# Block 2 of a graph and attention kernel: helper steps, value products and the convolution placed one per unit, normalization moved between engines

## The edit

- The value products of a quarter are done one of eight steps per unit from unit 10 on, in place of two lumps of four steps.
- The steps in BESIDE are placed anew; a convolution half is four steps in four units; each half of the second feed-forward product is two. What follows ln2 (names in POST_B) runs one batch later than before; the last batch has a table of its own that does it for two batches.
- The attention output is divided by its row sums in another way: GpSimd spreads the reciprocals to 128x1024, TensorE transposes these (rt0, rt1), and VectorE multiplies them with the transposed output. Before, the output was transposed, divided, and transposed back (or0, or1, ot0, ot1).
- All low halves of the transposes are evacuated by VectorE; before, ScalarE did 12 of 32. VectorE does it directly after the minimum, TensorE its transposes directly after the scores, before helper steps.
- ln1's scaling and relu go from ScalarE to GpSimd, and the applying of the norms (lng, ln2, ln3) from VectorE to GpSimd, except for the first or last batch. The norm's mean is subtracted as it is; VectorE adds epsilon.

```diff
+    0: ([], ["x2t0", "ln1_stats0"]), 1: (["x2t1"], ["w10", "ln1_stats1"]), 2: ([], ["w11", "ln1_mv", "ln1_relu"]),
+    3: ([], ["w12"]), 4: ([], ["w13"]), 5: (["h1t0"], ["gelu"]), 6: (["h1t1"], ["g0"]), 7: ([], ["g1"]),
+    8: ([], ["w20a", "gsplit"]), 9: ([], ["w20"]), 10: ([], ["w21a", "gmid", "rden"]), 11: ([], ["w21", "x1b"]),
+    12: ([], ["ag0a", "ln3_stats0"]), 13: ([], ["ag0b", "ln3_stats1"]), 14: ([], ["ag0c", "ln3_mv"]), 15: ([], ["ag0", "ln3_apply"]),
+    16: (["rt0"], ["rt1"]), 17: ([], ["ag1a", "lng_stats0"]), 18: ([], ["ag1b"]), 19: ([], ["ag1c"]), 20: ([], ["ag1"]),
+    21: ([], ["wo0", "lng_stats1"]), 22: ([], ["wo1", "lng_mv", "lng_apply"]), 23: ([], ["ln2_stats0"]), 24: ([], ["ln2_stats1"]),
+    25: ([], ["lng_relu", "keep"]), 26: (["x1t0"], ["x1t1"]), 27: ([], ["q0"]), 28: ([], ["q1", "qstack", "ln2_mv", "ln2_apply"]),
+    29: ([], ["k0"]), 30: ([], ["k1", "kstack"]), 31: (["v0"], ["v1"]),
...
-AV_AT = (10, 12)
-
-LO_BY_SCALAR = (1, 9, 12, 14, 23, 25, 26, 27, 28, 29, 30, 31)
-COPY_AT = 12
+AV_AT = 10
+COPY_AT = AV_AT + T
...
+        def apply_pool(c, n, k, rows_, done):
+
+            L = ln[c]
+            hold(L["rstd_done"], n * 2 + k + 1)
+            for t in range(T):
+                ins = nc.gpsimd.tensor_scalar(rows_[:, t, :], rows_[:, t, :], L["mv"][:, t, 0:1], L["rstd"][:, t:t + 1],
+                                              ALU.subtract, ALU.mult)
+            ins.then_inc(done, 1)
...
+            if s == "ln1_relu":
                 L = ln["next"]
                 hold(L["rstd_done"], n * 2 + 1)
-                nc.gpsimd.tensor_tensor(L["nmr"][:, :], L["nm"][:, :], L["rstd"][:, :], ALU.mult).then_inc(nmr_done, 1)
+                for t in range(T):
+                    ins = nc.gpsimd.tensor_scalar(h1x[:, t, :], h1x[:, t, :], L["mv"][:, t, 0:1], 0.0, ALU.subtract, ALU.max)
+                ins.then_inc(h1_sub, 1)
+                hold(h1_sub, n * 1)
+                for t in range(T):
+                    ins = nc.gpsimd.tensor_scalar(h1x[:, t, :], h1x[:, t, :], L["rstd"][:, t:t + 1], 0.0, ALU.mult, ALU.add)
+                ins.then_inc(h1_done, 2)
...
+                if s in ("rt0", "rt1"):
+                    cols = slice(HALF * k, HALF * (k + 1))
+                    if k == 0:
+                        hold(oT_done, (n + 1) * (T // QT))
+                    hold(aux_ready, value)
+                    nc.vector.tensor_tensor(fT[:, cols], bank, oT[:, cols], ALU.mult).then_inc(aux_free, 1)
...
                 for u in range(UNITS):
                     low_unit(bt, u)
+                    if bk != 0 or u >= 2:
+                        evac_lo(*late(bt, u, 2))
                     aside(0, u)
-                    if (bk != 0 or u >= 2) and late(0, u, 2)[1] not in LO_BY_SCALAR:
-                        evac_lo(*late(bt, u, 2))
                     aside(1, u)
...
                     if u % 2 == 0:
                         scores_pair(bt, u, par)
-                    aside(0, u)
                     if bk != 0 or u >= 2:
                         transpose_unit(*late(bt, u, 2))
-                    for half, at in enumerate(AV_AT):
-                        found = quarters(u, at)
-                        if found and not (found[1] and bk == 0):
-                            q, ago = found
-                            values_half(bt - ago, q, par if ago == 0 else 1 - par, half)
+                    aside(0, u)
+                    ago, q, j = quarter_at(u, AV_AT)
+                    if not (ago and bk == 0):
+                        values_step(bt - ago, q, (par + ago) % 2, j, None if bk == 0 else start)
                     aside(1, u)
```

More of the change, by code:

```diff
@@ L297, in statistics, with moments @@
             L = ln[c]
-            i = n * 2 + k
             for t in range(HT * half, HT * (half + 1)):
                 ins = nc.vector.bn_stats(L["stats"][:, t, :], src[:, t, :])
[L301 to L306, removed]
+            if half == 1:
+                ins.then_inc(L["stats_done"], 1)
+        def moments(c, n, k):
+            L = ln[c]
+            i = n * 2 + k
             hold_dve(L["stats_done"], i + 1)
@@ L328, in dve_step @@
                 statistics("next", n, 0, h1x, k)
+            if s == "ln1_mv":
+                if not isinstance(n, int) or n > 0:
+                    hold_dve(lng_applied, n * 1)
+                moments("next", n, 0)
+                if isinstance(n, int) and n == 0:
+                    L = ln["next"]
+                    hold_dve(L["rstd_done"], 1)
+                    nc.vector.scalar_tensor_tensor(out=L["nmr"][:, :], in0=L["mv"][:, :, 0], scalar=-1.0, in1=L["rstd"][:, :],
+                                                   op0=ALU.mult, op1=ALU.mult).then_inc(nmr_done, 1)
             if s == "gsplit":
@@ L345, in dve_step @@
                 statistics("next", n, 1, gf, k)
-            if s in ("lng_apply0", "lng_apply1"):
-                apply("next", n, 1, gf, k, lng_applied)
-                if isinstance(n, int) and n == 0 and k == 1:
+            if s == "lng_mv":
+                hold_dve(h1_done, n * 2 + 2)
+                moments("next", n, 1)
+            if s == "lng_apply" and isinstance(n, int) and n == 0:
+                    apply("next", n, 1, gf, lng_applied)
                     nc.vector.wait_ge(lng_applied, 1)
@@ L392, in pe_step @@
             if s in ("ag0a", "ag1a"):
-                bank_free(value + 1)
+                bank_free(value)
                 if s == "ag0a":
@@ L532, in lists @@
                 steps = [s for u in range(T) for half in AUX1_LAST[u] for s in half] + TAIL1
-                banked = [s for s in steps if (s in BANKED and s not in POST2)
+                banked = [s for s in steps if (s in BANKED and lag_of(s) < 0)
                           or s in ("pw0", "pw1", "norm", "last", "nd", "ot0", "ot1", "fo0", "fo1")]
@@ L998, in _ @@
                 if s in PREP2:
-                    P2.dve_step(s, 0, value or base(B - 1) + order.index("ag1") + 1)
+                    P2.dve_step(s, 0, base(B - 1) + order.index(AFTER[s]) + 1 if s in AFTER else value)
             dve.wait_ge(off_ready, 2 * T)
@@ L1230, in block2 @@
         PER = len(BANKED)
[L1231 to L1242, removed]
+        PREPS = len([s for s in BANKED if lag_of(s) < 0])
@@ new lines, in block2, with beside, value @@
+        LATE = len([s for s in BANKED if lag_of(s) == 2])
+        def beside(bt, bk):
+            if bk == B - 1:
+                table = {u: BESIDE_LAST.get(u, ([], [])) for u in range(UNITS)}
+            else:
+                keep = lambda s: bk is None or bk >= lag_of(s)
+                table = {u: [[s for s in half if keep(s)] for half in BESIDE[u]] for u in range(UNITS)}
+            order = [s for u in range(UNITS) for half in table[u] for s in half if s.rstrip("'") in BANKED]
+            start = (0, PREPS)[bk] if bk in (0, 1) else bt * PER - (PER - PREPS) - LATE
+            def value(s):
+                name = s.rstrip("'")
+                name = PART_OF.get(name, AFTER.get(name, name))
+                return start + order.index(name + s[len(s.rstrip("'")):]) + 1 if name in BANKED else None
+            return table, order, start, value
@@ L1244, in block2 @@
         P2 = Preparation(nc, banks, shared, prep, aux_ready, aux_free, held_pool, held_dve, held_pe)
         def batches(eng, body):
-            body(0, 0, 0)
-            with eng.Fori(0, (B - 2) // 2) as i:
-                for k in (1, 2):
+            for bt in (0, 1):
+                body(bt, bt % 2, bt)
+            with eng.Fori(0, (B - 4) // 2) as i:
+                for k in (2, 3):
                     body(i * 2 + k, k % 2, None)
-            body(B - 1, (B - 1) % 2, B - 1)
+            for bt in (B - 2, B - 1):
+                body(bt, bt % 2, bt)
@@ L1253, in bank_of @@
         def bank_of(s, n):
-            spare = isinstance(n, int) and n == B - 1 and s[-1] in "13"
+            spare = isinstance(n, int) and n == B - 1 and PART_OF.get(s, s)[-1] in "13"
             return banks[:, 0, :] if spare else aux
@@ L1288, in step @@
                     hold(x1_done, n * 1 + 1)
+                    if not isinstance(n, int) or n > 1:
+                        hold(x1_back, n * 16 - 16)
                     sp.dma_start(rows(kept_dram[par]), h1x[:, :, :]).then_inc(x1_kept, 16)
@@ L1303, in swap_halves, with post_step @@
                     sp.dma_start(dst[a:a + 2 * HD, :], src[b:b + 2 * HD, :]).then_inc(swap_in, 16)
-            def post_step(s, n, value):
+            def post_step(s, n, value, par):
+                if s == "x1b":
+                    if value is not None:
+                        hold(aux_free, value)
+                    sp.dma_start(x1b, rows(kept_dram[par])).then_inc(x1_back, 16)
                 if s == "ln3_stats0":
@@ L1320, in body @@
             def body(bt, par, bk):
-                table, order = beside(bk)
+                table, order, start, value = beside(bt, bk)
                 if bk != B - 1:
```

(100 more changed lines are left out.)

232 lines of the change are left out of this document (113 added, 119 removed), and 14 rows, old and new, of tables (BESIDE, BESIDE_LAST).

## The program it belongs to

```python
h = jnp.maximum(_layernorm(x), 0.0)
x = x + _L0_gnn_ref(h, adj, ...)              # block 1
h = jnp.maximum(_layernorm(x), 0.0)           # block 2: ln1
xp = einsum('mn,bnf->bmf', 2*L/lam_max - I, h)
x1 = relu(_layernorm(xp @ Wc + bc, g1, be1)) + h          # "lng"
q, k, v = x1 @ Wq, x1 @ Wk, x1 @ Wv                       # 4 heads of 32
scores = where(adj > 0, q @ k.T / sqrt(32), -1e9)
o = (softmax(scores) @ v) @ Wo + bo
x2 = _layernorm(x1 + o, g2, be2)                          # ln2
m = gelu(x2 @ W1 + b1) @ W2 + b2
x = x + _layernorm(x2 + m, g3, be3)                       # ln3
```

## The kernel as it stood

| | |
|---|---|
| time, median of 3 | 1381.7 us (1380.61 to 1384.31) |
| profiled execution, its own time | 1381.81 us |
| its span | 1380.0 us |
| TensorE matmul busy | 1173.2 us (85%) |
| VectorE busy | 885.4 us (64%) |
| ScalarE busy | 826.5 us (60%) |
| GpSimd busy | 406.7 us (29%) |
| mean granted TensorE clock | 0.961 |

### Profiler output for the unedited kernel

One profiled execution on the slowest core, in us unless ns is written; L12 is line 12 of the kernel. 1 busy time (PEld: TensorE's weight loads), 2 busy tenths in 40 slices (PEclk: granted clock), 3 DMA queues, 4 the chain that ended last, 5 costly groups with the idle time before them and its releaser, 6 DMA issues.

```text
span 1380.0 us, 28320 instructions
## 1 busy us (share of the span) xinstructions
PE 1173.2 (85%) x10162; PEld 763.8 (55%) x10162; DVE 885.4 (64%) x2074; ACT 826.5 (60%) x1468; POOL 406.7 (29%) x404
## 2 busy tenths in 40 slices
PE   4699999999984888899899798888889889988853
PEld 2455555555662555665566475565566557554532
DVE  5776767767743575676776567667666667666632
ACT  3444554445412658668758757957766885785731
POOL 3333333333320210342332232323234223222121
PEclk9899999999996999999999999999999999999976
DMA  6001101110002002002002101200200210210011
GB/s 191 16 1 32 31 0 30 30 30 18 14 16 69 2 16 54 2 16 67 19 2 70 34 1 47 55 2 28 75 2 1 70 32 2 54 32 1 17 31 31
DMA packets 65231, 42.84 MB, mean 31 GB/s; under 512 B 2256, under 2 KB 62032, under 8 KB 65104
## 3 DMA queue, kind: packets, MB, share of 16 engines
q1 hardware_dynamic: 65104, 41.17, 10.8%
HBM read 22.28 MB, written 12.58 MB: 25 GB/s over the span
## 4 chain that ended last, share of the span: by engine, by line
PE 40%; ACT 12%; DVE 8%; issue 6%; POOL 2%; DMA 0%; DVEq 0%; ACTq 0%; SPq 0%; POOLq 0%
PE banks L1661 10%; PE banks L1650 7%; PE banks L383 6%; PE banks L1676 5%; ACT prob L1431 4%; PE banks L371 3%; DVE prob L1563 3%; PE banks L1634 3%; PE banks L1626 2%; PE banks L415 2%; PE banks L364 2%; ACT h1x L268 1%; ACT pt L1452 1%; ACT pt L1441 1%; ACT hid L1426 1%
## 5 line engine op out<-in xcount | busy, mean ns | idle before, releaser
L1563 DVE CUSTOM_DVE_ANT_0 prob<-banks,off 128x1024 f32<-128x1024 f32 x256 | 310.3, 1218 | 191.8 <-PE banks L1650 188.9
L1431 ACT ACTIVATE prob<-prob,ntop 128x1024 f32<-128x1024 f32 x256 | 294.4, 1150 | 27.9 <-DVE ntop L1563 20.7
L1661 PE MATMUL banks<-ident,prob 128*128 128x128 f32 x2048 | 278.7, 280 | 30.1 <-ACT pt L1441 22.8
L1661 PEld LDWEIGHTS banks<-ident,prob 128*128 128x128 f32 x2048 | 230.0, 143 | 129.2 <-issue 93.9
L1452 ACT ACTIVATE pt<-banks 128x512 f32<-128x512 f32 x256 | 153.2, 598 | 83.9 <-PE banks L1661 82.1
L1650 PE MATMUL banks<-qk 32*128 32x512 f32 x512 | 148.8, 658 | 42.1 <-DVE ntop L1563 28.1
L1650 PE MATMUL banks<-kswap,qswap 32*128 32x512 f32 x512 | 148.8, 658 | 0.0
L760 ACT ACTIVATE prob<-banks,nmax 128x1024 f32<-128x1024 f32 x64 | 71.3, 1113 | 122.9 <-DVE nmax L882 122.8
L1068 PE MATMUL banks<-hT 128*128 128x512 f32 x256 | 127.1, 620 | 6.3 <-ACT prob L760 4.8
L1572 DVE COPY pt<-banks 128x512 f32<-128x512 f32 x160 | 109.7, 686 | 30.7 <-PE banks L1661 30.6
L1676 PE MATMUL banks<-pt,vrow 128*32 128x256 f32 x2048 | 125.9, 387 | 0.7 <-issue 0.7
(11 more groups left out here) (152 smaller groups left out, 1716.2 us busy)
## 6 DMA issues: line engine op xcount, KB each, us to landing
xin<-in_x SPq DMA_DIRECT2D x8, 512.0 KB, 4.5
pt<-in_adj SPq DMA_DIRECT2D x8, 512.0 KB, 10.5
after_block<-xn SPq DMA_DIRECT2D x8, 512.0 KB, 3.5
h1x<-after_block SPq DMA_DIRECT2D x8, 512.0 KB, 4.1
x_of_two_batches<-h1x SPq DMA_DIRECT2D x8, 512.0 KB, 3.2
qswap<-qk SPq DMA_DIRECT2D x16, 256.0 KB, 3.4
hid<-x_of_two_batches SPq DMA_DIRECT2D x8, 512.0 KB, 5.5
hid<-after_block SPq DMA_DIRECT2D x8, 512.0 KB, 4.0
```

What stands on the lines that cost most here:

```text
L1431: nc.scalar.activation(prob[:, u % SLOTS, :], prob[:, u % SLOTS, :], ACT.Exp, bias=ntop[:, u:u + 1], scale=-1.0, accum_out=den[:, par, u:u ...
L1563: nc.vector.tensor_tensor_reduce(prob[:, u % SLOTS, :], scores[u % 2], off[:, u // H, :], 1.0, 3.0e38, ALU.add, ALU.min, ntop[:, u:u + 1]) ...
L1661: ins = nc.tensor.transpose(banks[:, BANK_T + half, P * q:P * (q + 1)], prob[:, u % SLOTS, P * t:P * (t + 1)], ident[:, :])
```

## Forecast, written ahead of the run

TensorE was taken to bound block 2 (105.7 of 120 us busy); about 9 us per batch over six batches, 54 us, plus 2 us in the final chain, less about 6 us waits: 1381.7 - 50 = 1332 us, 8 in 10 between 1298 and 1372.

## Timing with the edit

Slower: a run takes 7.5% more time than it did.

The changed kernel took 1486.37 us (median of 4 runs, 1484.7 to 1488.81) against 1383.01 us for the kernel before on the same chip: a ratio of 1.0748, 95% interval 1.0721 to 1.0776. That is 103 us slower, where 50 us faster had been forecast.

The account below looks back on a forecast made before the run.

Parts of the forecast that it names:

- the price of new waits: Whole kernel: "a little goes back in new waits", about 6 us, set against the gains.
- way to the slower side: Graph layer's second norm and second-to-last norm: GpSimd late, waits 4 to 6 us each, batch +3 us, 1405 us; slower 0.12.
- The 7 to 8 us of idle per batch: Block 2, TensorE: evenly placed value and helper steps recover 7 to 8 of 13.7 us idle per batch.
- the first and the last batch give nothing together: First batch had few collisions, last inherits one more feed-forward: together no gain, beside six full batches giving 54 us.
- No engine came near TensorE in busy time: Block 2: after the moves of work, no engine comes near TensorE, busy 105.7 of 120 us; vanished idle decides.
- ScalarE did lose its work: ScalarE loses 12 low evacuations, 7.2 us per batch, and the first norm's relu, about 3.3 us.
- VectorE's total hardly moved: VectorE per batch: plus 8.2 us for 12 low evacuations, minus 8.7 us for 24 normalizing steps given to GpSimd.

## Looking back

### Why the prediction was wrong

**The main cause.** The change gave GpSimd 40 norm steps per batch (the apply of three norms, and the two passes of ln1's relu, each over eight tiles), and their results come too late for the places at which the other engines read them. They take 24 x 0.79 + 8 x 0.71 + 8 x 0.37 = 27.6 us of GpSimd per batch. With these loops cut to one tile of eight, and nothing else touched, the changed kernel fell from 1486.4 to 1389.9 us: 96 of the 103 us. With them alone put into the kernel before, that kernel rose from 1382.6 to 1455.9 us. In block 2 of the changed kernel TensorE stood 89 us behind GpSimd, against 3.2 us before: 41.4 us for the relu behind the graph layer's norm (lng), for which VectorE itself waited 43.6 us for GpSimd, 29.9 us for ln1's relu, 10.0 us for ln2, and 7.8 us for the reciprocals that GpSimd spreads. With the mean added negated in place of subtracted, the eight applies of a norm were 2.7 us shorter and the kernel took 1458.5 us.

**The slow clock comes on top.** The graph layer's norm and ln1's relu stop TensorE for 4 to 6 us once per batch each. After a stop of 4.0 us the same score matmuls took 1.23 us instead of 0.70, and over 450 to 1290 us the mean granted clock was 0.94 instead of 0.99. It returned to 0.98 with the loops shortened. Of the 102 us by which the profiled span fell with them, TensorE's idle time from 450 us on gave 70 us (193.5 to 123.4) and its busy time, for the same matmuls, 32 us (842.1 to 810.1). So about 32 us is what the slower clock cost; this is read from busy sums, no run held the clock alone.

**The step that failed is the price of new waits.** The prediction put "a little", 6 us, for all of them. Behind GpSimd they came to 89 us, and the slower clock came with them; other waits fell, so TensorE's idle time from 450 us on grew from 149.0 to 193.5 us and its busy time from 781.0 to 842.1 us. It had the mechanism as its way to the slower side (a scale, eight applies and two wide steps must fit into three units) but put it at 1405 us and within a chance of 0.12 of being slower. The chain could have been bounded from durations of before: 1.65 us for the scale, two wide steps at 2.36 us, and eight applies. Three units at 3.6 us are 10.8 us. With VectorE's 0.28 us per tile the sum is 8.6 us, with its 0.52 us for this norm (VectorE's wait beside a wide step of GpSimd's is in it) 10.5 us, and both fit; with GpSimd's measured 0.79 us it is 12.7 us (13.1 us in the timeline) and does not. No row of before had that step on GpSimd, and the prediction neither priced it nor said that the answer hung on it. The Trainium skill, in "GPSIMD Engine Reference", section 4.1 (Engine selection), advises VectorE for elementwise work on a tile, GpSimd being about twice as slow for two inputs and roughly at line rate for one. Here the step with one input and two per-partition scalars took 0.79 us against 0.28 us, nearly 3 times as long, and with add for subtract 0.45 us, 1.6 times: the advice to keep it on VectorE is borne out, the figure for one input is not, and the measurement decides.

**The slower case did not follow from its own numbers.** It took 4 to 6 us of waiting for each of two late norms, lng and ln2, and no idle recovered, yet let a batch grow by only 3 us. Two such waits are 8 to 12 us per batch, over six batches 48 to 72 us, so about 1430 to 1454 us and not 1405 us. Measured, the wait per batch was 5.9 us for lng (41.4 / 7) but only 1.4 us for ln2 (10.0 / 7), and 4.3 us for ln1's relu (29.9 / 7), a third late chain that the prediction did not have. A middle batch grew by 10.4 us, from 112.7 to 123.1 us (the sums of the rows of the table below).

**The 7 to 8 us of idle per batch were not a gain either.** With GpSimd's loops cut the changed kernel is free of its main cost, and still took 1389.9 us, 0.7% above the kernel before, not 50 us below. From 450 us to the end of the span (930 us before, 933.5 us there) TensorE's busy time and idle time were 781.0 and 149.0 us before, and 810.1 and 123.4 us there. So with the loops cut 26 us of idle were gone, where 7 to 8 us in each of six batches (42 to 48 us) had been forecast, and 29 us of busy time came, a term that the prediction did not have. The value products alone went from 125.9 to 163.9 us and the convolution from 78.6 to 84.7 us; the groups overlap in time, and the transposing passes before the feed-forward fell by 11 us, so these don't add up to the 29 us. For the value products the cause is shown: a step by itself costs more than four in a row. Put back into lumps in the changed kernel they took 134.6 us instead of 170.7 us, though the kernel took 1492.3 us, since TensorE then waited for VectorE's evacuations. For the convolution it was not tried. One new collision came too: the gelu with its two table loads, 4.5 us of ScalarE, stands ahead of ScalarE's evacuation of the second transposed half of ln1's output; TensorE waited for it up to 4.2 us at a time (21.7 us in all). And the prediction let the first and the last batch give nothing together. By the starts of VectorE's minimum the first seven batches took 774.4 us before, 848.5 us in the changed kernel and 764.5 us with the loops cut; the last batch, which has the new table of its own, took 96.6, 124.0 and 108.9 us up to its last minimum. So with the loops cut the seven batches gained 10 us, and the last one lost 12 us.

The time from one even unit to the next, as the starts of VectorE's minimum in the traces give it (median of four middle batches, us; before, changed, and with GpSimd's loops cut), shows all three:

| unit | 0 | 2 | 4 | 6 | 8 | 10 | 12 | 14 | 16 | 18 | 20 | 22 | 24 | 26 | 28 | 30 |
|---|---|---|---|---|---|---|---|---|---|---|---|---|---|---|---|---|
| before | 4.8 | 4.9 | 7.5 | 8.9 | 6.1 | 8.6 | 13.0 | 4.2 | 9.5 | 6.4 | 8.3 | 6.6 | 7.6 | 5.0 | 5.1 | 6.2 |
| changed | 7.4 | 6.1 | 11.7 | 9.3 | 6.3 | 6.3 | 7.0 | 7.0 | 7.6 | 6.8 | 6.7 | 6.9 | 11.5 | 8.1 | 6.2 | 8.2 |
| loops cut | 6.8 | 6.1 | 5.8 | 12.5 | 6.3 | 6.3 | 7.0 | 7.0 | 7.6 | 6.8 | 6.7 | 6.9 | 6.2 | 6.1 | 6.2 | 7.8 |

The changed kernel is as even as meant from unit 8 to 23, and faster there than before (54.6 us against 62.7 us). It loses at 4 (ln1's relu) and at 24 and 26 (the graph layer's norm); without these two the gelu's collision moves to 6. The pairs of units that took 4.2 to 5.1 us before (0, 2, 14, 26, 28) take 6.1 us or more in both.

**What was right.** No engine came near TensorE in busy time, ScalarE did lose its work (its busy time fell from 826.5 to 763.1 us), and VectorE's total hardly moved (885.4 to 891.6 us). None of this carried the end, because a chain's latency decided and not a busy share.

**What stays open.** With the norms back on ScalarE and VectorE at these places the kernel took 1453.9 us, as the two were then late for TensorE themselves (40.5 us for VectorE's evacuation, 18.9 and 21.5 us for ScalarE's). What each further part (the order within a unit, all evacuations on VectorE, the new division) gives or costs was not tried one by one; together they come to the 0.7%. No run moved the readers of GpSimd's results further back instead, and none had the last batch's table alone. In the run with the loops cut most tiles go on without the norm; the durations of VectorE's minimum and of the transposes stayed those of before, but that other values have no influence was not tested by itself.

### What to carry to other kernels

Before work goes to an idle engine, add up the whole chain from its input to its reader, with that engine's duration for that very step, and set it against the distance to the reader; a low busy share says nothing about this. If no row has the step on that engine, the forecast hangs on that number: widen the range and the chance of slower accordingly. Spreading helper steps evens a pipeline, but count what a step costs alone, and look which step now stands ahead of each evacuation.

### What the runs showed of the hardware

- The time of GpSimd's 128x128 float32 step with one input and two operations depends on the operations: subtract and mult 0.79 us, add and mult 0.45 us, subtract and max 0.71 us, add and max 0.72 us, mult and add (with constant 0) 0.37 us. VectorE needed 0.27 us for either add and mult or subtract and mult (2.14 us for eight).
- VectorE's eight steps of this kind took 4.17 us instead of 2.14 us where a 2.36 us step of GpSimd's with two 128x1024 float32 inputs ran beside them (kernel before, 717.9 us), because one of the eight took 2.38 us instead of 0.34 us.
- The value products' matmuls, eight at a time with other work between, cost 170.7 us for 2048; in groups of 32, in an otherwise equal kernel, they cost 134.6 us. The mean of one was 0.41 us in both, so what differs is how far they overlap.
- Behind a stop of TensorE of 4.0 us the granted clock was 0.50 instead of 1.00 and the score matmuls took 1.23 us instead of 0.70 us, while the kernel before, whose many waits for VectorE's minimum were at most 1.7 us long, kept 0.99 on average from 450 to 1290 us.
